# One chain of moments and one of roots in the key stage of a decoder layer, and another order on VectorE

### What does this kernel compute?

```python
x = x + attn(layernorm(x))             # convolution, 16 heads, projection
x = x + xattn(layernorm(x), ctx, mask, ...)
x = x + ffn(layernorm(x), ...)

def xattn(hidden_states, kv):          # 32 heads of 128
    x = hidden_states * rsqrt(mean(hidden_states**2) + EPS) * ln_weight
    q, k, v = x @ w_q.T, kv @ w_k.T, kv @ w_v.T
    score = where(m, q @ k.T + position_bias, -inf)
    return hidden_states + (softmax(score) @ v) @ w_out.T
```

### What was edited?

The moments of all eight tiles are computed in one chain after pair 1 (before: four tiles after pair 0, four after pair 4), with the statistics of the last four tiles after pair 0 (before: pair 1); the roots in one chain after pair 4 (before: after pairs 2 and 6). The rows of norming, row_out, residual and turning follow at other pairs. In the first pair the four additions of the projection come ahead of the rests of T2, and T4's first rest behind S3. In the second quarter (c == 1) the low half of the head's output is made ahead of the softmax's normalisation, the rests of two weights at the quarter's end, and ScalarE rounds these two weights after the high half.

```diff
--- before.py
+++ after.py
@@ -63,8 +63,10 @@
 SKIP = 2 * KT + 2 * KP
 KEY_HALF = {"A11": 0, "A12": 1, "S2": 2, "S3": 3, "A22": 4, "S1": 5, "S4": 6}
 KEY_SUMS = {"C11": 1, "u2": 2, "u3": 3, "C21": 4, "C22": 5, "u4": 6, "C12": 7}
-ROWS_OUT = {5: (0, 1), 6: (2, 3), 10: (4, 5), 11: (6, 7)}
-ROWS_IN = {7: (0,), 8: (1,), 9: (2,), 12: (3,), 13: (4,), 14: (5,), 15: (6, 7)}
+NORMED = {4: 0, 9: HB}
+TURNED = {6: 0, 8: 2, 11: 4, 13: 6}
+ROWS_OUT = {6: (0, 1), 7: (2, 3), 11: (4, 5), 12: (6, 7)}
+ROWS_IN = {8: (0,), 9: (1,), 10: (2,), 13: (3, 4), 14: (5,), 15: (6, 7)}
 TAKEN = ["c1", "C11", "u2", "u3", "C21", "u4", "C12"]
 ORDER = sorted((i, m, h) for m, s in SLOT.items() for h, i in enumerate(s))
 
@@ -624,8 +626,8 @@
 
             def row_norm(b):
 
-                if b % HB == 0:
-                    act.wait_ge(u_rdy, b // HB + 1)
+                if b == 0:
+                    act.wait_ge(u_rdy, 1)
                 if b >= HB:
 
                     act.wait_ge(tp_mm, B + b - HB + 1)
@@ -755,12 +757,12 @@
                     half_hi("A22", p + 1)
                     half_hi("S1", p + 1)
                     half_hi("S4", p + 1)
-                if p in (3, 8):
-                    for b in range(HB * (p // 8), HB * (p // 8) + HB):
+                if p in NORMED:
+                    for b in range(NORMED[p], NORMED[p] + HB):
                         row_norm(b)
-                if p in (5, 7, 11, 13):
-                    xtile_hi({5: 0, 7: 2, 11: 4, 13: 6}[p])
-                    xtile_hi({5: 1, 7: 3, 11: 5, 13: 7}[p])
+                if p in TURNED:
+                    xtile_hi(TURNED[p])
+                    xtile_hi(TURNED[p] + 1)
             act.wait_ge(xq_mm, 1)
             nc.scalar.copy(qt[:], bank[0][:, :]).then_inc(xq_sb, 1)
 
@@ -785,10 +787,12 @@
 
             def quarter(c, q, back, tail=False):
                 probabilities(c)
-                if isinstance(c, int) and c in FIRST_SPLITS:
+                if isinstance(c, int) and c == 2:
                     first_quarters_split(*FIRST_SPLITS[c])
                 if back:
                     head_hi_out(c - 1)
+                if isinstance(c, int) and c == 1:
+                    first_quarters_split(*FIRST_SPLITS[c])
                 queries(c + 1)
                 if not tail:
                     if isinstance(c, int) and c == 0:
@@ -897,13 +901,13 @@
             def stats(b):
                 nc.vector.bn_stats(st[:, b, :], acc[:, b, :]).then_inc(st_rdy, 1)
 
-            def moments(n, turn=1):
-
-                dve.wait_ge(st_rdy, B * turn + HB * (n + 1))
-                for b in range(HB * n, HB * n + HB):
+            def moments(n, turn=1, tiles=HB):
+
+                dve.wait_ge(st_rdy, B * turn + HB * n + tiles)
+                for b in range(HB * n, HB * n + tiles):
                     ins = nc.vector.bn_aggr(mv[:, b, :], st[:, b, :])
                 link(ins)
-                cols = slice(HB * n, HB * n + HB)
+                cols = slice(HB * n, HB * n + tiles)
                 link(nc.vector.tensor_scalar(ve[:, cols], mv[:, cols, 1], EPS, None, ALU.add))
                 rsqrt(cols)
 
@@ -979,11 +983,9 @@
                 dve.wait_ge(pj_mm, b + 1)
                 nc.vector.tensor_tensor(acc[:, b, :], acc[:, b, :], PJ[b][:, :], ALU.add).then_inc(pj_add, 1)
 
-            def rms(n):
-
-
-
-                cols = slice(HB * n, HB * n + HB)
+            def rms():
+
+                cols = slice(0, B)
                 v, r = mv[:, cols, 1], rs[:, cols]
                 nc.vector.tensor_scalar(r1[:, cols], r, 1.0, None, ALU.add)
                 nc.vector.tensor_tensor(mr[:, cols], mv[:, cols, 0], r, ALU.mult)
@@ -1128,16 +1130,16 @@
 
             sums_lo("T1", 0, 1)
             sums_lo("T3", 0, 2)
-            sums_lo("T2", 0, 3)
             half_lo("A11", 0)
             half_lo("A12", 0)
-            sums_lo("T4", 0, 4)
+            for b in range(HB, B):
+                project_add(b)
+            sums_lo("T2", 0, 3)
             sums_lo("T2", 1, 5)
             half_lo("S2", 0)
             sums_lo("T3", 1, 6)
-            for b in range(HB, B):
-                project_add(b)
             half_lo("S3", 0)
+            sums_lo("T4", 0, 4)
             sums_lo("T4", 1, 7)
             half_lo("A22", 0)
             sums_lo("T1", 1, 8)
@@ -1147,19 +1149,15 @@
             for p in range(KP):
                 keys_of(p)
                 if p == 0:
-                    moments(0)
-                if p == 1:
                     for b in range(HB, B):
                         stats(b)
-                if p == 2:
-                    rms(0)
+                if p == 1:
+                    moments(0, 1, B)
                 if p == 4:
-                    moments(1)
-                if p == 6:
-                    rms(1)
-                if p in (6, 8, 12, 14):
-                    xtile_rest({6: 0, 8: 2, 12: 4, 14: 6}[p])
-                    xtile_rest({6: 1, 8: 3, 12: 5, 14: 7}[p])
+                    rms()
+                if p in TURNED:
+                    xtile_rest(TURNED[p])
+                    xtile_rest(TURNED[p] + 1)
 
 
             def quarter(c, q, back, front, adds=None):
@@ -1181,7 +1179,9 @@
                             ALU.add, ALU.min, nmx[:, 0, b:b + 1]).then_inc(xs_max, 1)
                     if adds:
                         add_out(*adds, 2, HB)
-                    if isinstance(c, int) and c in FIRST_SPLITS:
+                    if isinstance(c, int) and c == 1:
+                        low_half(c)
+                    if isinstance(c, int) and c == 2:
                         group_rest(*FIRST_SPLITS[c])
                     dve.wait_ge(xs_exp, 4 * c + 4)
                     nc.vector.reciprocal(rinv[:, 0:HB], sums[:, 0, 0:HB]).then_inc(xs_rcp, 1)
@@ -1194,12 +1194,17 @@
                 turn = front and not (isinstance(c, int) and c >= END)
                 if turn:
                     turn_blocks(c)
-                if back:
-                    dve.wait_ge(xo_hi, c)
-                    nc.vector.tensor_tensor(r_o[:, 1, :], TX[:, :], r_o[:, 0, :].bitcast(F32), ALU.subtract)\
-                        .then_inc(xo_lo, 1)
+                if back and not (isinstance(c, int) and c == 1):
+                    low_half(c)
                 if turn:
                     own_blocks()
+                if isinstance(c, int) and c == 1:
+                    group_rest(*FIRST_SPLITS[c])
+
+            def low_half(c):
+                dve.wait_ge(xo_hi, c)
+                nc.vector.tensor_tensor(r_o[:, 1, :], TX[:, :], r_o[:, 0, :].bitcast(F32), ALU.subtract)\
+                    .then_inc(xo_lo, 1)
 
             def turn_blocks(c):
 
@@ -1559,10 +1564,10 @@
                 key_product("A11", p, quarter_of(0, 0))
                 key_product("A12", p, quarter_of(1, 0))
                 if p == 0:
-                    pe.wait_ge(t_lo, 5)
+                    pe.wait_ge(t_lo, 4)
                 key_product("S2", p, sum_of("T2"))
                 if p == 0:
-                    pe.wait_ge(t_lo, 6)
+                    pe.wait_ge(t_lo, 5)
                 key_product("S3", p, sum_of("T3"))
                 if p == 0:
                     pe.wait_ge(t_lo, 7)
@@ -1583,8 +1588,8 @@
 
             for p in range(KP):
                 keys_of(p)
-                if p in (5, 7, 11, 13):
-                    turn_two({5: 0, 7: 2, 11: 4, 13: 6}[p])
+                if p in TURNED:
+                    turn_two(TURNED[p])
 
             def scores(g, q):
```

### Where does the old version spend its time?

The page is one execution under the profiler, slowest core; times in us unless marked ns, Lnnn a source line. Parts: engine busy times, 40 slices in busy tenths (PEclk is TensorE's granted clock), DMA queues, the critical chain, the costliest instruction groups (busy, mean ns, idle before and its releaser), DMA issues.

```text
span 1019.8 us, 17604 instructions
## 1 busy us (share of the span) xinstructions
PE 994.8 (98%) x5408; PEld 835.6 (82%) x5408; DVE 707.9 (69%) x2216; ACT 604.7 (59%) x1939; POOL 230.2 (23%) x217
## 2 busy tenths in 40 slices
PE   8998998899999999999999999999999999999998
PEld 7877776787788878888888888888888888888886
DVE  7338888799998757666665765755765865856456
ACT  3128768434443377666776766667676766767531
POOL 2604513635475310101101010101101010111100
PEclk9999999999999999999999999999999999999999
DMA  8101100344354423222212311321321321310002
GB/s 264 63 22 42 53 11 33 106 171 157 134 196 175 145 95 107 81 63 74 81 43 61 100 54 41 111 64 41 100 65 51 87 77 41 98 50 29 32 1 83
DMA packets 52597, 84.20 MB, mean 83 GB/s; under 512 B 7232, under 2 KB 14400, under 8 KB 52544
## 3 DMA queue, kind: packets, MB, share of 16 engines
q1 hardware_dynamic: 49680, 82.33, 25.2%
q10 hardware_dynamic: 2864, 1.22, 0.5%
HBM read 64.65 MB, written 18.87 MB: 82 GB/s over the span
## 4 chain that ended last, share of the span: by engine, by line
PE 86%; DVE 9%; ACT 3%; issue 2%; DMA 0%; SPq 0%; DVEq 0%; ACTq 0%
PE bank L1356 23%; PE bank L1357 22%; PE bank L1358 22%; PE bank L1600 5%; PE bank L1618 5%; PE bank L1450 2%; PE bank L1489 1%; ACT sc L666 1%; DVE r_a L1081 1%; PE bank L1459 1%; PE bank L1680 1%; PE bank L1694 1%; DVE vals L1093 1%; DVE sc L1030 1%; DMA acc<-in_x 0%
## 5 line engine op out<-in xcount | busy, mean ns | idle before, releaser
L802 ACT COPY pt<-blocks 32x128 f32<-32x128 f32 x720 | 213.6, 297 | 16.4 <-DVE blocks L1208 7.4
L450 POOL TENSOR_TENSOR bm<-maskb,pb 128x512 f32<-128x512 bf16 x64 | 75.4, 1178 | 550.0 <-DVE nmx L1179 550.0
L771 ACT ACTIVATE sc<-sc,nmx 128x128 f32<-128x128 f32 x256 | 99.8, 391 | 114.4 <-DVE nmx L1179 114.4
L1179 DVE CUSTOM_DVE_ANT_0 sc<-bank,bm 128x128 f32<-128x128 f32 x256 | 58.9, 286 | 77.2 <-issue 77.1
L1356 PE MATMUL bank<-r_x,r_a 128*128 128x512 f32 x256 | 105.1, 411 | 0.0
L1356 PE MATMUL bank<-r_q,r_o 128*128 128x512 f32 x256 | 100.9, 394 | 2.6 <-DVE r_o L1199 2.5
L1357 PE MATMUL bank<-r_x,r_a 128*128 128x512 f32 x256 | 99.9, 390 | 0.0
L1358 PE MATMUL bank<-r_x,r_a 128*128 128x512 f32 x256 | 99.9, 390 | 0.0
L1356 PE MATMUL bank<-r_q,r_c 128*128 128x512 f32 x256 | 99.8, 390 | 0.0
L1358 PE MATMUL bank<-r_q,r_o 128*128 128x512 f32 x256 | 99.7, 389 | 0.0
L1357 PE MATMUL bank<-r_q,r_o 128*128 128x512 f32 x256 | 99.6, 389 | 0.0
(11 more groups left out here) (229 smaller groups left out, 2340.8 us busy)
## 6 DMA issues: line engine op xcount, KB each, us to landing
ring<-in_xv SPq DMA_DIRECT2D x32, 256.0 KB, 2.7
ring<-in_xk SPq DMA_DIRECT2D x32, 256.0 KB, 2.8
kt<-keys SPq DMA_DIRECT2D x32, 256.0 KB, 2.6
ring<-in_xq SPq DMA_DIRECT2D x32, 256.0 KB, 3.9
ring<-in_xo SPq DMA_DIRECT2D x32, 256.0 KB, 3.8
kt_b<-keys SPq DMA_DIRECT2D x32, 256.0 KB, 2.7
ring<-in_ctx_t SPq DMA_DIRECT2D x16, 256.0 KB, 2.8
keys<-sc SPq DMA_DIRECT2D x16, 256.0 KB, 2.0
```

The source lines that it names most:

```text
L450: nc.gpsimd.tensor_tensor(bm[:, q % 2, :, :], maskb[:, HB * n:HB * n + HB, :], pb[:, h, :].unsqueeze(1).broadcast_to((P, HB, P)), ALU.add)\
L771: nc.scalar.activation(t, t, ACT.Exp, scale=-1.0, bias=nmx[:, 0, b:b + 1], accum_out=sums[:, 0, b:b + 1]).then_inc(xs_exp, 1)
L802: ins = nc.scalar.copy(pt_b[j * SQ:(j + 1) * SQ, :, i * SQ:(i + 1) * SQ], turned_in[i * SQ:(i + 1) * SQ, j, :, :])
L1179: nc.vector.tensor_tensor_reduce(scb[:, b, :], SX[:, b * P:(b + 1) * P], bm[:, q % 2, b, :], -1.0, BIG, ALU.add, ALU.min, nmx[:, 0, b:b + ...
```

### How fast was the old version?

| what | before |
|---|---|
| median of 3 runs | 1022.24 us (1020.61 to 1024.11) |
| profiled execution, its time | 1021.58 us |
| profiled execution, its span | 1019.8 us |
| TensorE busy | 994.8 us (98%) |
| VectorE busy | 707.9 us (69%) |
| ScalarE busy | 604.7 us (59%) |
| GpSimd busy | 230.2 us (23%) |
| granted TensorE clock | 1.0 |

### What was expected?

TensorE was taken to bound the key stage, with VectorE nearly full. Gains of 1.2 us (key sums, net), 1.1 us (first pair) and 1.4 us (second quarter) sum to 3.7 us, from 1022.2 to 1018.6 us, range 1016.0 to 1021.2.

### Faster or slower?

Change in run time: -0.45%.

The changed kernel took 1016.75 us (median of 6 runs, 1015.64 to 1017.84), the kernel before beside it 1022.06 us (6 runs). The ratio is 0.9955, with a 95% interval of 0.9945 to 0.9966: 4.6 us won at the middle of the ratio, 5.3 us by the medians. The spans of the two profiled executions differ by 5.1 us (1019.8 and 1014.7 us). VectorE's busy time fell from 707.9 to 697.1 us; TensorE's hardly moved, from 994.8 to 994.2 us. So the gain is TensorE's idle time.

A forecast was written before the change was run, and what follows sets the result against it.

The forecast's parts named there:

- the first pair: Key stage's first pair: additions moved ahead of T4's 1.2 us rest and one more win about 1.1 of TensorE's 1.9 us wait.
- the second quarter: Second quarter: the 2.0 us wait for the low half goes, some 0.6 us comes for turned probabilities; gain 1.4 us.
- the rest of VectorE's savings: Stretch the change touches: VectorE's savings beyond TensorE's 6.3 us of waits fall into slack and win nothing.
- the chains: Key stage: single moment and root chains end 2.4 us of key-sum waits; ScalarE's row norms cost 1.2 back; net 1.2 us.
- the ceiling: Stretch the change touches: TensorE's waits of 2.4, 2.0 and 1.9 us, together 6.3 us, are all that can be won.
- The other side: Pair five and the turns behind: stretched root chain delays ScalarE, TensorE loses 5 us, giving 1024 us; slower had chance 0.04.

### Why was the prediction right?

The forecast was 1018.6 us, faster; measured were 1016.75 us, inside the range of 1016.0 to 1021.2 us. Of the three terms of its sum of 3.7 us (which leads from 1022.24 to 1018.5 us), one was too small by 1.2 us, one came close because two errors cancelled, and one was right.

**The main cause.** TensorE bounds the key stage and stood idle in it, and in the second quarter behind it, for three reasons: VectorE's late additions (1.9 us), VectorE behind with the key sums (2.4 us) and the late low half of the second quarter (2.0 us). The change took all three away and brought two waits of 2.0 and 0.8 us. In the two traces the first pair became 2.3 us shorter, the rest of the key stage 1.0 us and the quarters behind it 1.4 us: 4.7 us, against 4.6 us by the measured ratio of 0.9955. VectorE's busy time fell by 10.8 us, but that was worth only what TensorE had waited for: with the single chains alone the ratio was 0.9996 (0.9987 to 1.0005). That the rest of VectorE's savings would go into slack was right. Timed alone, only the second quarter's part is clear of noise; for the first pair and the chains the account rests on the traces and on two further runs, told below.

**Mis-sized: the first pair.** The forecast gave 1.1 of the 1.9 us, from the number of instructions ahead of the third product: one rest of 1.2 us and another fewer, one addition more. The trace shows 2.3 us: nearly the whole wait, and 0.5 us of an earlier one, TensorE's for ScalarE's copy of a value (from 0.72 to 0.26 us). The step that failed is that an instruction was taken to cost the same in its new place. While GpSimd made its sums, a VectorE subtraction of two SBUF tiles of 128x512 (a low rest) took 1.2 to 1.8 us; once GpSimd was done, at 195.5 us before and 194.2 us after, it took 0.68 us; four additions with one PSUM input each took 2.47 us at either time. The new order puts the additions beside GpSimd and the subtractions behind it. With the additions moved but T4's rest left ahead of the third product, so that VectorE had as many instructions ahead of it as before, the wait still fell from 1.9 to 0.6 us and the rests took 0.68 us. The Trainium skill, in "SBUF — State Buffer", section "SBUF: two separate sides", says that VectorE and GpSimd share a pair of SBUF ports under an exclusive lock, and that a VectorE instruction with two SBUF inputs is blocked for as long as a GpSimd instruction that reads SBUF holds it. The trace agrees as to who is slowed: 1.78 us against 0.68 us for the same rest of T2, 1.17 against 0.74 us for the same sum of GpSimd, and no change for the additions; whether the ports are locked or shared by turns it does not tell.

**Mis-sized: the chains.** The forecast took 2.4 us off and gave 1.2 back, for ScalarE that stands behind the roots in the same pair. The mechanism was right, and the 1.2 us given back were too few: ScalarE waited 6.06 us for the roots, normed four rows in 2.9 us, and TensorE waited 1.96 us for the copy behind them. With the norms one pair later this wait was gone, and the ratio was 0.9923 (0.9910 to 0.9937) in place of 0.9955 (2.3 us in the trace). The net gain of 1.0 us in the trace, close to the forecast's 1.2, is more than 2.4 less 2.0. Matmuls of 0.39 us overlap and start every 0.23 us, so a wait, counted from the end of the last one, costs 0.16 us more than its row says, and the start behind the first matmul of 0.47 us comes after 0.30 us in place of 0.23: some 0.23 us for each wait, and three waits became one. The forecast had 1.2 in place of the 2.0 us and nothing for what a wait costs beyond its row; that its net came out close was luck.

**Right: the second quarter.** The low half was to come ahead of the two weight rests, so that TensorE's wait of 2.0 us for it goes. Forecast were 1.4 us, with a new wait of 0.6 us; the trace shows 1.4 us and a new wait of 0.8 us. The waits alone give 2.0 - 0.8 = 1.2 us, so the exact 1.4 is in part luck. With this part alone the ratio was 0.9980 (0.9971 to 0.9989).

**Wrong: the ceiling.** The forecast said that the 6.3 us of waits are all that can be won. With the row norms one pair later the kernel won 7.7 us (1013.51 against 1021.22 us); in its trace the three stretches are 6.95 us shorter, although a new wait of 0.8 us stands in them. The 0.23 us for each wait and the 0.5 us of the copy of a value, which the forecast had left out, are part of that. For the rest of the 7.7 us the granted clock plays a part: among the executions with a mean granted clock of 1.0, twelve of 27 and all five, the difference is 7.2 us. What a fall of it does shows in two profiled executions, one with the chains alone and one with the additions moved and T4's rest left: TensorE stood for 1.9 and 2.0 us, the granted clock fell behind the wait from 2.4 to 1.2 GHz for some 3.4 us, and the stretch became 1.55 and 1.52 us longer. A wait can thus cost nearly twice its length, and in other executions of the same wait it does not: in the trace of the kernel before the clock stayed at 1.0 behind both waits.

**The other side.** The forecast's way to 1024 us, a stretched chain of roots and 5 us lost behind it, did not come: the chain of eight took 5.1 us, and TensorE lost 2.0 us.

**What stays open.** The parts timed alone give 0.7 us for the first pair, 0.1 to 0.4 us for the chains and 1.9 to 2.0 us for the quarter, less than the whole. The trace shows 0.6 us of that: with the first pair alone TensorE runs ahead of VectorE's two-piece chains, and the waits for the key sums grow from 2.4 to 3.0 us. For the rest the intervals, about 0.9 us either way, and the falls of the clock behind the waits that each part keeps, leave room. Among the executions with a mean granted clock of 1.0 alone (three, three and six, picked afterwards) the parts give 0.8, 0.8 and 1.4 us, again less than the 4.7 us of the two traces, so the clock is not shown to be the reason of the rest; it stays open.

### What carries over to other kernels?

Saved work on an engine is worth the waits of the bounding engine that it ends, not its busy time. Look, too, at which of an engine's instructions run beside which of another's: put VectorE's PSUM readers beside GpSimd's work and its two-SBUF-input instructions behind it, where the order is free. When a producer and its consumer move, leave a stage between them; here one pair of distance was worth 2.3 us in the trace, half as much as the whole change.

### What did the runs show of the hardware?

A VectorE subtraction of two SBUF tiles of 128x512 float32 took 0.68 us alone and 1.2 to 1.8 us while GpSimd worked; four additions with a PSUM input each took 2.47 us in both cases. GpSimd was slowed too: a sum of 128x256 took 1.17 us beside the subtractions and 0.74 us beside the additions. A chain of small operations costs hardly more for 128x8 than for 128x4: moments 4.2 against 3.9 us, roots 5.1 against 4.9 us. A wait of TensorE of 1.9 to 2.0 us is in some executions followed by about 3.4 us at half the granted clock, which cost 1.5 us; all five timed executions of the kernel with the row norms one pair later, whose longest wait from 175 us on to 390 us is 1.1 us, had a mean granted clock of 1.0, against 12 of the 27 of the kernel before.
